# Moving the second weight scales behind the ternary weights and q's and k's lower halves in the first batch

## The chip, the cores and the metric

The kernel runs on one core of a Trainium2 chip. Its engines work side by side, each through its own list of instructions in order: TensorE (PE: matmul, PEld: the load of its stationary operand), VectorE (DVE), ScalarE (ACT), GpSimd (POOL) and SyncE (SP), which here only issues DMAs. They wait for each other through semaphores. The metric is the device time of one execution in microseconds (us); lower is better.

## The reference

For eight batches of 512 tokens of width 256 it computes

```
xn  = layernorm(x)
out = x + attention(xn) + ffn(xn)

attention: q, k, v = xn @ Wq, xn @ Wk, xn @ Wv      # 16 heads of 16
           each token sees itself and the 63 before it; softmax; @ Wo
ffn:       h = gelu(xn @ ternary(W_fc).T)            # 256 -> 1024
           h = layernorm(h) * ln_w + ln_b
           h @ ternary(W_proj).T                     # 1024 -> 256
ternary(W): gamma = mean(|W|) + 1e-6;  sign(W) * min(round(|W| / gamma), 1)
```

## The kernel before

Each float32 operand of a product is split into an upper and a lower float16 half, and a product takes three of the four half-by-half matmuls. ScalarE rounds a result out of PSUM to the upper half (`xt_upper`, `qk_upper`, `v_upper`, `weight_upper`, `gelu_upper`), VectorE subtracts that from the same result for the lower half (`xt_lower`, `qk_lower`, `v_lower`, `weight_lower`, `gelu_lower`). PSUM holds a ring of three `big` and a ring of two `small` buffers; a job of TensorE takes the next buffer of its ring, and waits until what stood there three (or two) jobs ago has been read.

The order of TensorE's jobs is a table of (batch, kind, number): `FIRST` (lines 266 to 290), then `PERIOD` twice, then `LAST`. Kinds that matter here: `wmax` and `spread` find the largest |weight| over all partitions and spread it to them, number 0 for Wq and Wk, number 1 for Wv, Wo and ln_w; `sums` adds |W_fc| (0) or |W_proj| (1) up; `warm` multiplies constants into a buffer that nobody reads; `xt` transposes xn; `qk` makes q (0) and k (1); `fc` makes a quarter of the hidden layer; `v`; `crow` multiplies ln_w and ln_b into the ternary W_proj; `sa` makes scores of one stretch of 64 tokens for their maxima; `gt` transposes the hidden layer, `st`, `pv`, `ct`, `wo` and `proj` are the rest of attention and of the second product.

The other engines' orders are written out as calls. For the first batch: on VectorE `largest(i)` and `scales(i)` turn the maxima into powers of two (`inv2`), `thresholds(i)` and `ternary(i)` make the ternary weights (`fc_t` for 0, `proj_t` for 1, two passes over 2048 columns each), `split_norm` splits ln_w and ln_b, `hidden_statistics` and `statistics` are the two layer norms, `copy_row` reads `crow`, `maximum` reduces the scores to `negmax`. On ScalarE `weight_upper(1)` needs `scales(1)`, and `weight_lower(1)` on VectorE needs `weight_upper(1)`. `ternary(1)` stands behind `weight_lower(1)` on VectorE. On TensorE `v` waits for Wv's lower half (line 1545), `crow` for `proj_t` (line 1669), and the scores stand behind `crow`. ScalarE also issues four DMAs that copy k's upper half into its stack (`load_upper_keys`, line 792), SP the other eight; `sa` waits for all twelve. The third score job takes the buffer of `v`, free after `v_lower`; the fourth and fifth those freed by the first two maxima; the transposes of batch 1 the one freed by the third.

Of the kernel before, what the change touches and what calls it, by code (L numbers as in the profile page):

```python
# [5 lines left out]
def attention_and_ternary_ffn(  # L6
# [30 lines left out]
    P = 128  # L37
# [22 lines left out]
    with ctx:  # L60
        def sb(name, shape, dt):
            return ctx.enter_context(nc.sbuf_tensor(name, shape, dt))

        def sem(name):
            return ctx.enter_context(nc.semaphore(name))
# [9 lines left out]
        wmax = sb("wmax", [4, 2], fp32)  # L75
# [21 lines left out]
        onehot = sb("onehot", [P, NP, W], bf16)  # L97
# [32 lines left out]
        flat = p_parts[:].rearrange("p a s u n -> p (a s u n)")  # L130
# [18 lines left out]
        big = [ctx.enter_context(nc.psum_tensor(f"big{i}", [P, 2, 512], fp32)) for i in range(3)]  # L149
# [81 lines left out]
        onehot_ready = sem("onehot_ready")  # L231
# [15 lines left out]
        def count(b, name, n):  # L247

            _, per, unit = PER[name]
            return (b * per + n) * unit  # L250

        def at(b, name, n):

            return PER[name][0], count(b, name, n)
# [6 lines left out]
        def sig(name):  # L261
            return PER[name][0], PER[name][2]

        FIRST = [(0, "wmax", 0), (0, "spread", 0), (0, "warm", 0), (0, "xt", 0), (0, "sums", 0), (0, "wmax", 1),
# [49 lines left out]
        ORDER = FIRST + [(p + ahead, kind, n) for p in range(2) for ahead, kind, n in PERIOD if p + ahead < NB] + LAST  # L316

# [4 lines left out]
        IN_BIG = ("xt", "qk", "v", "fc", "sa", "st", "gt")  # L322


        slot, before = {}, {}
        for ring, is_big in ((big, True), (small, False)):
            jobs = [j for j in ORDER if (j[1] in IN_BIG) == is_big and j[1] != "warm"]
            for i, j in enumerate(jobs):
                slot[j] = ring[i % len(ring)]
                before[j] = jobs[i - len(ring)] if i >= len(ring) else None  # L330

        def wait_slot(eng, job):

            if before[job]:
                b, kind, n = before[job]
                eng.wait_ge(*at(b, READ_OUT[kind], 2 * (n + 1) if kind == "gt" else n + 1))
# [369 lines left out]
        def _(act):  # L706
# [19 lines left out]
            @per_batch  # L726
            def qk_upper(b, i):
                act.wait_ge(*at(b, qk_done, i + 1))
                if b > 0:
                    act.wait_ge(*at((b - 1) // 2, stacks_loaded[(b - 1) % 2], 12))  # L730
                s.activation(qk_split[:, i, :, 0, :], slot[b, "qk", i][:], ACT.Copy).then_inc(*sig(qk_hi_ready))  # L731
# [12 lines left out]
            @per_batch  # L744
            def gelu(b, t):
                act.wait_ge(*at(b, fc_done, t + 1))
                if b > 0:
                    act.wait_ge(*at(b - 1, hidden_step, t + 1))
                s.activation(gel[:, t], slot[b, "fc", t][:].rearrange("p a n -> p (a n)"), ACT.Gelu).then_inc(  # L749
                    *sig(gelu_ready))  # L750
# [28 lines left out]
            def weight_upper(i):  # L779
                act.wait_ge(scales_ready, i + 1)  # L780
                for k in (2 * i, 2 * i + 1):
                    s.activation(w_hi[:, k], w_raw[:, k], ACT.Copy, scale=inv2[:, k:k + 1]).then_inc(w_hi_ready, 1)
# [21 lines left out]
            xt_upper(0)  # L804
            absolute(1)
            qk_upper(0, 0)
            weight_upper(1)
            qk_upper(0, 1)
            load_upper_keys()
            gelu(0, 0)  # L810
            gelu(0, 1)
            gelu(0, 2)
            gelu(0, 3)
            v_upper(0)
# [157 lines left out]
        def _(dve):  # L972
            v = nc.vector
# [25 lines left out]
            @per_batch  # L999
            def xt_lower(b):  # L1000
                dve.wait_ge(*at(b, xt_hi_ready, 1))
                v.tensor_tensor(xt_lo[:], slot[b, "xt", 0][:], xt_hi[:], ALU.subtract).then_inc(*sig(xt_ready))

            @per_batch
            def qk_lower(b, i):
                dve.wait_ge(*at(b, qk_hi_ready, i + 1))
                v.tensor_tensor(qk_split[:, i, :, 1, :], slot[b, "qk", i][:], qk_split[:, i, :, 0, :],
                                ALU.subtract).then_inc(*sig(qk_ready))
# [94 lines left out]
            def largest(i):  # L1103
                n = 2 + i
                dve.wait_ge(*at(0, wmax_done, i + 1))
                v.tensor_reduce(wmax[0:n, i:i + 1], slot[0, "wmax", i][0:n, 0:P], AX.X, ALU.max).then_inc(*sig(wmax_read))
                dve.wait_ge(*at(0, wmax_read, i + 1))
                v.tensor_scalar(diag[0:n, i, 0:n], ident[0:n, 0:n], wmax[0:n, i:i + 1], None, ALU.mult).then_inc(diag_ready, 1)
# [23 lines left out]
            def thresholds(i):  # L1132
                col = slice(5 + i, 6 + i)
                dve.wait_ge(*at(0, sums_done, i + 1))
                v.tensor_scalar(scaled[:, col], slot[0, "sums", i][:, 0:1], 1.0 / (D * HID), EPS, ALU.mult,
                                ALU.add).then_inc(dve_pre, 1)
                pre[0] += 1
                dve.wait_ge(dve_pre, pre[0])
                v.tensor_scalar(theta[:, i:i + 1], scaled[:, col], 0.5, None, ALU.mult)
                v.tensor_scalar(ntheta[:, i:i + 1], scaled[:, col], -0.5, None, ALU.mult).then_inc(*sig(theta_ready))  # L1140

            def ternary(i):
                raw, to = ((fc_raw, fc_t), (proj_raw, proj_t))[i]
                raw = raw.rearrange("p k n -> p (k n)")
                dve.wait_ge(*at(0, theta_ready, i + 1))
                v.tensor_scalar(below[:, i], raw, ntheta[:, i:i + 1], None, ALU.is_lt).then_inc(below_ready[i], 1)
                dve.wait_ge(below_ready[i], 1)
                v.scalar_tensor_tensor(out=to[:].rearrange("p k n -> p (k n)"), in0=raw, scalar=theta[:, i:i + 1],
                                       in1=below[:, i], op0=ALU.is_gt, op1=ALU.subtract).then_inc(ternary_ready[i], 1)
# [29 lines left out]
            weight_lower(0)  # L1179
            xt_lower(0)  # L1180
            thresholds(0)
            largest(1)
            ternary(0)
            scales(1)
            qk_lower(0, 0)
            thresholds(1)
            weight_lower(1)
            qk_lower(0, 1)
            split_norm()
            ternary(1)  # L1190
            hidden_statistics(0, 0)
# [309 lines left out]
        def _(pe):  # L1501
            mm = nc.tensor.matmul
            PARTS = ((0, 0), (0, 1), (1, 0))
            xt = (xt_hi, xt_lo)
# [1 line left out]
            gt = (g_hi, g_lo)  # L1506
            cts = (ct_hi, ct_lo)
            ps_hl = (p_hi, p_lo)
            WARM = (3, 5)

            def job(b, kind, n):
                if kind != "warm":
                    ps = slot[b, kind, n]
                    wait_slot(pe, (b, kind, n))
                if kind == "warm":

                    if n == 0:
                        pe.wait_ge(onehot_ready, 1)
                    flat = onehot[:].rearrange("p i q -> p (i q)")
                    for i in range(WARM[n]):  # L1520
                        mm(big[2][:, 1], flat[:, 0:P], flat, start=True, stop=True)
                elif kind == "xt":
                    pe.wait_ge(*at(b, xn_ready, 1))
                    for k in range(KD):
                        for t in range(NT):
# [3 lines left out]
                elif kind == "qk":  # L1529
# [4 lines left out]
                    for m in range(KD):  # L1534
                        i = 0
                        for k in range(KD):
                            for pw, px in PARTS:
                                last = mm(ps[:, m], wt[pw][:, n, k, m * P:(m + 1) * P], xt[px][:, k],  # L1538
                                          start=(i == 0), stop=(i == 3 * KD - 1))
                                i += 1  # L1540
                    last.then_inc(*sig(qk_done))
                elif kind == "v":
# [3 lines left out]
                    for t in range(NT):  # L1546
                        i = 0
                        for k in range(KD):
                            for px, pw in PARTS:
                                last = mm(ps[:, t // 2, (t % 2) * D:(t % 2 + 1) * D],  # L1550
                                          xt[px][:, k, t * P:(t + 1) * P], wt[pw][:, 2, k],
                                          start=(i == 0), stop=(i == 3 * KD - 1))
                                i += 1
                    last.then_inc(*sig(v_done))
                elif kind == "fc":
# [4 lines left out]
                    for a in range(2):  # L1560
                        i = 0
                        for k in range(KD):
                            for px in range(2):
                                last = mm(ps[:, a], xt[px][:, k, n * P:(n + 1) * P], fc_t[:, k, a * L:(a + 1) * L],  # L1564
                                          start=(i == 0), stop=(i == 2 * KD - 1))
# [21 lines left out]
                elif kind == "mt":  # L1587
                    pe.wait_ge(*at(b, max_ready, NJ))
                    n = 4 * NJ
# [7 lines left out]
                elif kind == "st":  # L1597
# [3 lines left out]
                    for u in range(2):  # L1601
                        rows = slice(u * W, (u + 1) * W)
                        mm(ps[:, u], mask_k[rows, 1 if n == 0 else 0], onehot[rows].rearrange("p i q -> p (i q)"),  # L1603
                           start=True, stop=False)
# [13 lines left out]
                elif kind == "proj":  # L1618
# [4 lines left out]
                    for i in range(NH):  # L1623
                        for pg in range(2):
                            last = mm(ps[:, 0:D], gt[pg][:, i, n * P:(n + 1) * P], proj_t[:, i],  # L1625
                                      start=(i == 0 and pg == 0), stop=(i == NH - 1 and pg == 1))
                    last.then_inc(*sig(proj_done))
                elif kind == "pv":
# [5 lines left out]
                    for i in range(NP):  # L1634
                        for k, (pp, pw) in enumerate(PARTS):
                            last = mm(ps[:, i * VC:(i + 1) * VC], ps_hl[pp][:, (b * NJ + n) % PB, i], vals[:, b % 2, pw, n // 2, i],  # L1636
                                      start=(k == 0), stop=(k == 2))
# [7 lines left out]
                elif kind == "wo":  # L1645
# [3 lines left out]
                    i = 0  # L1649
                    for u in range(2):  # L1650
                        for pc, pw in PARTS:
                            last = mm(ps[:, 0:D], cts[pc][:, u, n * P:(n + 1) * P], wt[pw][:, 3, u],  # L1652
                                      start=(i == 0), stop=(i == 5))
# [28 lines left out]
            for b, kind, n in ORDER:  # L1682
                job(b, kind, n)
# [39 lines left out]
```

## Time and profile before

| | us |
|---|---|
| median of 3 runs (lowest, highest) | 396.02 (395.78, 396.27) |
| the profiled execution's own time | 395.66 |
| its span, first to last instruction | 393.9 |
| lies around the span | 1.76 |

Durations below are of the profiled execution. The granted clock of TensorE is given as a share of its upper level, 2.4 GHz: 1.00 is that, 0.50 is 1.2 GHz. In a timeline each row has the start, the time, the engine, the line, the operation, what it writes and reads, and in brackets how long the engine was idle before and what ended that.

### The profile page before, as it was taken

Reading aid. Unit: us, or ns where it says so; the run is one execution under the profiler, and the core shown is the slowest. Engines: PE = TensorE matmul, PEld = TensorE weight load, DVE = VectorE, ACT = ScalarE, POOL = GpSimd, SP = SyncE. Lnnn points to the kernel's source line nnn. Section 1 sums busy time; section 2 is a strip of 40 time slices with the busy share of each in tenths; the row PEclk is TensorE's granted clock in tenths of the full one; section 3 lists DMA queues with packets and bytes.
Section 4 is the critical chain, followed back from the end, with each engine's and each line's share of the span. In section 5 each row is a group of like instructions: output and inputs, shape, how many; then the busy total and the mean of one; then the engine's idle time right before and its main releaser. Section 6 shows DMA issues by size and latency. Waiting matters only on the chain.

```text
span 393.9 us, 13464 instructions
## 1 busy us (share of the span) xinstructions
PE 371.4 (94%) x5798; PEld 266.0 (68%) x5798; DVE 321.0 (81%) x649; ACT 287.5 (73%) x329; POOL 231.7 (59%) x186
## 2 busy tenths in 40 slices
PE   1896899999999999999999999999999999999994
PEld 0344655876588776776587766776677775788873
DVE  3798988599969996899959997799959898998554
ACT  2656168978978698767977698767886698768871
POOL 7901025866685547755575448755576548679871
PEclk9899699999999999999999999999999999999999
DMA  8578029501932087022920177022921176003002
GB/s 283 160 91 95 2 47 165 83 3 33 153 37 52 15 151 109 2 65 46 188 28 27 41 149 109 4 63 46 189 27 30 39 107 100 2 17 81 30 20 78
DMA packets 30684, 29.22 MB, mean 74 GB/s; under 512 B 5664, under 2 KB 29280, under 8 KB 30624
## 3 DMA queue, kind: packets, MB, share of 16 engines
q1 hardware_dynamic: 30048, 27.83, 38.7%
q10 hardware_dynamic: 576, 0.52, 1.3%
q8 instruction: 46, 0.75, 0.9%
q14 instruction: 14, 0.11, 0.1%
HBM read 7.35 MB, written 4.19 MB: 29 GB/s over the span
## 4 chain that ended last, share of the span: by engine, by line
PE 85%; DVE 6%; ACT 4%; DMA 1%; POOL 1%; ACTq 1%; issue 1%; POOLq 1%
PE small L1625 15%; PE big L1564 13%; PE small L1636 10%; PE big L1538 9%; PE big L1615 7%; PE big L1550 6%; PE big L1603 5%; PE big L1578 5%; PE small L1652 5%; PE big L1608 4%; PE big L1584 3%; PE big L1526 2%; PE small L1642 2%; DMA x_in<-in_x 1%; DVE negmax L1026 1%; ACT qk_split L731 1%
## 5 line engine op out<-in xcount | busy, mean ns | idle before, releaser
L578 POOL TENSOR_TENSOR p_parts<-probs,p_parts 128x1024 f16<-128x1024 f32 x64 | 136.3, 2134 | 112.6 <-ACT p_parts L762 112.6
L761 ACT ACTIVATE probs<-big,exp_scale 128x1024 f32<-128x1024 f32 x64 | 71.5, 1117 | 22.8 <-PE big L1608 20.7
L1026 DVE TENSOR_REDUCE negmax<-big 128x8 f32<-128x1024 f32 x64 | 77.5, 1222 | 4.8 <-PE big L1584 3.4
L762 ACT ACTIVATE p_parts<-big,exp_scale 128x1024 f16<-128x1024 f32 x64 | 71.4, 1115 | 0.0
L1625 PE MATMUL small<-proj_t,g_hi 128*128 128x256 f16 x256 | 57.7, 273 | 0.0
L1625 PE MATMUL small<-proj_t,g_lo 128*128 128x256 f16 x256 | 57.5, 272 | 0.0
L776 ACT ACTIVATE g_hi<-big,lnw_s 128x512 f16<-128x512 f32 x64 | 39.8, 690 | 16.4 <-PE big L1615 16.4
L1564 PE MATMUL big<-fc_t,xt_hi 128*128 128x512 f16 x128 | 48.5, 379 | 2.2 <-ACT gel L749 1.2
L1564 PE MATMUL big<-fc_t,xt_lo 128*128 128x512 f16 x128 | 48.5, 379 | 0.0
L1020 DVE SCALAR_TENSOR_TENSOR g_lo<-big,lnw_s,g_hi 128x512 f16<-128x512 f32 x64 | 46.5, 745 | 1.7 <-ACT g_hi L776 1.3
L1062 DVE SCALAR_TENSOR_TENSOR y_bufs<-small,rs,res 128x256 f32<-128x256 f32 x32 | 15.5, 483 | 29.9 <-PE small L1625 26.8
L1073 DVE TENSOR_TENSOR ctxn<-small,rden 64x128 f32<-64x128 f32 x128 | 36.9, 289 | 3.1
L749 ACT ACTIVATE gel<-big 128x1024 f32<-128x1024 f32 x32 | 32.5, 1026 | 8.0 <-PE big L1564 7.7
L1615 PE MATMUL big<-ident,gel 128*128 128x128 f32 x256 | 32.8, 276 | 0.0
L1578 PE MATMUL big<-mask_q,onehot 64*64 64x512 bf16 x256 | 26.9, 409 | 3.8 <-issue 2.2
L731 ACT ACTIVATE qk_split<-big 128x1024 f16<-128x1024 f32 x16 | 16.4, 1023 | 18.1 <-PE big L1538 17.6
L1608 PEld LDWEIGHTS big<-q_stack,k_stack 50*128 50x128 f16 x1024 | 23.9, 94 | 7.6
L1615 PEld LDWEIGHTS big<-ident,gel 128*128 128x128 f32 x256 | 28.0, 140 | 1.4 <-DVE g_lo L1020 0.2
L559 POOL TENSOR_TENSOR res<-x_in,csum 128x1024 f32<-128x1024 f32 x8 | 18.8, 2353 | 17.1 <-issue 17.1
L1584 PEld LDWEIGHTS big<-k_stack,q_stack 48*64 48x64 f16 x1024 | 23.0, 110 | 6.9 <-issue 1.0
L1625 PEld LDWEIGHTS small<-proj_t,g_hi 128*128 128x128 f16 x256 | 25.0, 98 | 3.6
L1625 PEld LDWEIGHTS small<-proj_t,g_lo 128*128 128x128 f16 x256 | 25.0, 98 | 2.7
(133 smaller groups left out, 810.0 us busy)
## 6 DMA issues: line engine op xcount, KB each, us to landing
q_stack<-qk_split SPq DMA_DIRECT2D x48, 128.0 KB, 4.3
k_stack<-qk_split SPq DMA_DIRECT2D x44, 128.0 KB, 6.3
x_in<-in_x SPq DMA_DIRECT2D x8, 512.0 KB, 5.7
out<-y_bufs SPq DMA_DIRECT2D x32, 128.0 KB, 2.8
v_odd<-v_even SPq DMA_DIRECT2D x16, 132.0 KB, 2.5
v_odd<-v_even SPq DMA_DIRECT2D x16, 99.0 KB, 2.2
gel<-in_w_fc SPq DMA_DIRECT2D x1, 1024.0 KB, 6.5
y_bufs<-in_w_proj SPq DMA_DIRECT2D x1, 1024.0 KB, 8.3
```

The costliest lines, as they stand in the source:

```text
L578: g.tensor_tensor(p_lo[:, (b * NJ + j) % PB], probs[:, (b * NJ + j) % PB], p_hi[:, (b * NJ + j) % PB], ALU.subtract).then_inc(*sig(p_lo_re ...
L761: s.activation(probs[:, (b * NJ + j) % PB].rearrange("p i (u q) -> p u i q", u=2), st, ACT.Exp, scale=exp_scale[:, 0:1]).then_inc(*sig(exp ...
L762: s.activation(p_hi[:, (b * NJ + j) % PB].rearrange("p i (u q) -> p u i q", u=2), st, ACT.Exp, scale=exp_scale[:, 0:1]).then_inc(*sig(p_hi ...
L776: s.activation(g_hi[:, i], slot[b, "gt", i // 2][:, i % 2], ACT.Copy, scale=lnw_s[:, i:i + 1]).then_inc(*sig(g_hi_ready))
L1020: v.scalar_tensor_tensor(out=g_lo[:, i], in0=slot[b, "gt", i // 2][:, i % 2], scalar=lnw_s[:, i:i + 1], in1=g_hi[:, i], op0=ALU.mult, op1= ...
L1026: v.tensor_reduce(negmax[:, :, j], slot[b, "sa", j][:].rearrange("p a (u k) -> p (a u) k", k=P), AX.X, ALU.max, negate=True).then_inc(*sig ...
L1564: last = mm(ps[:, a], xt[px][:, k, n * P:(n + 1) * P], fc_t[:, k, a * L:(a + 1) * L], start=(i == 0), stop=(i == 2 * KD - 1))
L1578: mm(ps[a * W:(a + 1) * W, u], onehot[rows, a], mask_q[rows, 1 if n == 0 else 0].rearrange("p u k -> p (u k)"), start=True, stop=False)
L1608: last = mm(ps[:, u, i * W:(i + 1) * W], k_stack[rows, b % 2, i, n * W:n * W + P], q_stack[rows, b % 2, i, n], start=False, stop=(i == NP ...
L1615: last = nc.tensor.transpose(ps[:, a, t * P:(t + 1) * P], gel[:, t, (2 * n + a) * P:(2 * n + a + 1) * P], ident[:])
L1625: last = mm(ps[:, 0:D], gt[pg][:, i, n * P:(n + 1) * P], proj_t[:, i], start=(i == 0 and pg == 0), stop=(i == NH - 1 and pg == 1))
L1636: last = mm(ps[:, i * VC:(i + 1) * VC], ps_hl[pp][:, (b * NJ + n) % PB, i], vals[:, b % 2, pw, n // 2, i], start=(k == 0), stop=(k == 2))
```

## The change

Four edits, all in the first batch:

- TensorE: both `warm` jobs (3 and 5 matmuls of constants) are gone. `spread` 1 moves from in front of k's products to behind the second quarter of the hidden layer, and `sums` 1 now stands in front of k's products alone.
- VectorE: `ternary(0)` and both `qk_lower` come before `largest(1)`, `scales(1)`, `thresholds(1)` and `weight_lower(1)`.
- ScalarE: `weight_upper(1)` moves from between q's and k's upper halves to behind the second gelu.
- The lines that kept `warm` out of the ring are dropped.

```
-        FIRST = [(0, "wmax", 0), (0, "spread", 0), (0, "warm", 0), (0, "xt", 0), (0, "sums", 0), (0, "wmax", 1),
-                 (0, "warm", 1), (0, "qk", 0), (0, "spread", 1), (0, "sums", 1), (0, "qk", 1), (0, "fc", 0),
-                 (0, "fc", 1), (0, "fc", 2), (0, "fc", 3), (0, "v", 0), (0, "crow", 0), (0, "sa", 0), (0, "sa", 1),
+        FIRST = [(0, "wmax", 0), (0, "spread", 0), (0, "xt", 0), (0, "sums", 0), (0, "wmax", 1),
+                 (0, "qk", 0), (0, "sums", 1), (0, "qk", 1), (0, "fc", 0), (0, "fc", 1), (0, "spread", 1),
+                 (0, "fc", 2), (0, "fc", 3), (0, "v", 0), (0, "crow", 0), (0, "sa", 0), (0, "sa", 1),
...
             qk_upper(0, 0)
-            weight_upper(1)
             qk_upper(0, 1)
             load_upper_keys()
             gelu(0, 0)
             gelu(0, 1)
+            weight_upper(1)
...
             thresholds(0)
+            ternary(0)
+            qk_lower(0, 0)
+            qk_lower(0, 1)
             largest(1)
-            ternary(0)
             scales(1)
-            qk_lower(0, 0)
             thresholds(1)
             weight_lower(1)
-            qk_lower(0, 1)
             split_norm()
             ternary(1)
...
-                if kind == "warm":
-
-                    if n == 0:
-                        pe.wait_ge(onehot_ready, 1)
-                    flat = onehot[:].rearrange("p i q -> p (i q)")
-                    for i in range(WARM[n]):
-                        mm(big[2][:, 1], flat[:, 0:P], flat, start=True, stop=True)
```

ScalarE's order in the first batch, from |W_proj| to the gelus (line 782 is `weight_upper`, 731 `qk_upper`, 799 the DMAs of k's upper half, 749 gelu):

```order
 L789 ACTIVATE scratch<-y_bufs 128x2048
-L731 ACTIVATE qk_split<-big 128x2x512
+L731 ACTIVATE qk_split<-big 128x2x512 x2
+L799 DMA k_stack<-qk_split 16x8x512 x4
+L749 ACT_TABLE_LOAD
+L749 ACTIVATE gel<-big 128x1024 x2
 L782 ACTIVATE w_hi<-probs,inv 128x512 x2
-L731 ACTIVATE qk_split<-big 128x2x512
-L799 DMA k_stack<-qk_split 16x8x512 x4
-L749 ACT_TABLE_LOAD
-L749 ACTIVATE gel<-big 128x1024 x4
+L749 ACTIVATE gel<-big 128x1024 x2
```

The two instructions of `weight_upper(1)` now stand behind the second upper half, four DMA issues, a table load and two gelus. The number of instructions on ScalarE is the same.

VectorE's order from the first thresholds on (line 1146 and 1148 are `ternary`, 1007 `qk_lower`, 1106 and 1108 `largest(1)`):

```order
 L1140 TENSOR_SCALAR ntheta<-scaled 128x1
+L1146 TENSOR_SCALAR p_parts<-gel,ntheta 128x2048
+L1148 SCALAR_TENSOR_TENSOR fc_t<-gel,theta,p_parts 128x2048
+L1007 TENSOR_TENSOR qk_split<-big,qk_split 128x2x512 x2
 L1106 TENSOR_REDUCE wmax<-small 3x1
 L1108 TENSOR_SCALAR diag<-ident,wmax 3x3
-L1146 TENSOR_SCALAR p_parts<-gel,ntheta 128x2048
-L1148 SCALAR_TENSOR_TENSOR fc_t<-gel,theta,p_parts 128x2048
```

The largest weights of Wv, Wo and ln_w are now found only after k's lower half. What follows on VectorE after the change (line 1129 is `weight_lower(1)`, 1154 to 1158 `split_norm`, the last two `ternary(1)`):

```order
L1140 TENSOR_SCALAR ntheta<-scaled 128x1
L1129 SCALAR_TENSOR_TENSOR w_lo<-probs,inv,w_hi 128x512 x2
L1154 CAST lnv_parts<-lnv 128x16
L1155 TENSOR_TENSOR lnv_left<-lnv,lnv_parts 128x16
L1156 CAST lnv_parts<-lnv_left 128x16
L1157 TENSOR_TENSOR lnv_left<-lnv_left,lnv_parts 128x16
L1158 CAST lnv_parts<-lnv_left 128x16
L1146 TENSOR_SCALAR p_parts<-y_bufs,ntheta 128x2048
L1148 SCALAR_TENSOR_TENSOR proj_t<-y_bufs,theta,p_parts 128x2048
```

From `weight_lower(1)` to `ternary(1)` the order is as before, but for the k half that stood behind the second of its rows.

## Rows read from the trace of the kernel before

**Rows 1.** A stretch: its length, busy PE, PEld, DVE, ACT, POOL, clock, DMA share, GB/s.

```profile
60.00:375.00 315.00, 314.69 (x5195) 230.32 (x5193) 263.33 (x538) 250.55 (x284) 202.97 (x148) 1.00 0.40 68
```

**Rows 2.** Chain that ended last, 39 to 45 us: start, time, what.

```profile
39.07 3.41 DVE negmax L1026 x3
...
42.52 1.97 PE big L1526 x8
```

**Rows 3.** Timeline of ACT, 12 to 33 us.

```profile
12.47 1.32 ACT L782 ACTIVATE w_hi<-probs,inv 128x512 f16<-128x512 f32 x2
...
22.59 1.33 ACT L782 ACTIVATE w_hi<-probs,inv 128x512 f16<-128x512 f32 x2 [1.07 <-DVE inv L1118]
23.83 1.00 ACT L731 ACTIVATE qk_split<-big 128x1024 f16<-128x1024 f32 x1
24.92 2.73 ACTq L799 DMA_DIRECT2D k_stack<-qk_split  x4
27.68 1.28 ACT L749 ACT_TABLE_LOAD   x1 [2.85 <-issue]
28.98 2.85 ACT L749 ACTIVATE gel<-big 128x1024 f32<-128x1024 f32 x3
31.99 1.02 ACT L749 ACTIVATE gel<-big 128x1024 f32<-128x1024 f32 x1 [0.16 <-PE big L1564]
```

**Rows 4.** Timeline of PE and PEld, 10 to 50 us.

```profile
10.72 1.57 PEld L1526 LDWEIGHTS big<-ident,xn 128*128 128x128 f32 x8 [0.97 <-ACT xn L715]
...
18.49 0.63 PE L1538 MATMUL big<-xt_hi,w_hi 128*128 128x512 f16 x1
18.92 0.63 PE L1538 MATMUL big<-xt_lo,w_hi 128*128 128x512 f16 x1
...
20.39 0.38 PE L1661 MATMUL small<-diag,ones 3*128 3x3 f32 x2
20.70 0.38 PE L1665 MATMUL small<-red,ones 128*128 128x1 f32 x2
...
23.10 0.38 PE L1538 MATMUL big<-xt_lo,w_hi 128*128 128x512 f16 x1
23.31 0.38 PE L1538 MATMUL big<-xt_hi,w_lo 128*128 128x512 f16 x1
...
37.21 0.41 PE L1578 MATMUL big<-mask_q,onehot 64*64 64x512 bf16 x4 [2.22 <-issue]
...
48.15 1.09 PE L1615 MATMUL big<-ident,gel 128*128 128x128 f32 x8
```

**Rows 5.** Timeline of DVE, 13 to 37 us.

```profile
13.21 1.50 DVE L1129 SCALAR_TENSOR_TENSOR w_lo<-probs,inv,w_hi 128x512 f16<-128x512 f32 x2 [1.82 <-ACT w_hi L782]
14.73 1.23 DVE L1002 TENSOR_TENSOR xt_lo<-big,xt_hi 128x1024 f16<-128x1024 f32 x1
...
16.18 0.27 DVE L1106 TENSOR_REDUCE wmax<-small 3x1 f32<-3x128 f32 x1
...
19.72 2.35 DVE L1148 SCALAR_TENSOR_TENSOR fc_t<-gel,theta,p_parts 128x2048 f16<-128x2048 f32 x1
...
25.62 1.22 DVE L1007 TENSOR_TENSOR qk_split<-big,qk_split 128x1024 f16<-128x1024 f32 x1
26.76 0.17 DVE L1154 CAST lnv_parts<-lnv 128x16 bf16<-128x16 f32 x1
...
28.99 2.35 DVE L1148 SCALAR_TENSOR_TENSOR proj_t<-y_bufs,theta,p_parts 128x2048 f16<-128x2048 f32 x1
...
35.67 1.23 DVE L1013 TENSOR_TENSOR v_even<-big,v_even 128x1024 f16<-128x1024 f32 x1 [1.42 <-ACT v_even L740]
```

**Rows 6.** Three stretches, columns as in rows 1.

```profile
16.80:19.20 2.40, 2.40 (x7) 0.89 (x6) 2.40 (x2) 0.00 (x0) 2.34 (x2) 0.50 0.58 200
24.80:34.40 9.60, 8.42 (x51) 4.79 (x50) 9.24 (x20) 5.20 (x6) 0.00 (x0) 1.00 1.16 117
39.90:46.70 6.80, 6.32 (x89) 4.37 (x90) 5.95 (x6) 1.02 (x1) 0.00 (x0) 0.51 0.01 2
```

More of the change, by code:

```diff
@@ L326, in attention_and_ternary_ffn @@
         for ring, is_big in ((big, True), (small, False)):
-            jobs = [j for j in ORDER if (j[1] in IN_BIG) == is_big and j[1] != "warm"]
+            jobs = [j for j in ORDER if (j[1] in IN_BIG) == is_big]
             for i, j in enumerate(jobs):
@@ L1508, in _ @@
             ps_hl = (p_hi, p_lo)
-            WARM = (3, 5)
             def job(b, kind, n):
-                if kind != "warm":
-                    ps = slot[b, kind, n]
-                    wait_slot(pe, (b, kind, n))
-                if kind == "warm":
-                    if n == 0:
-                        pe.wait_ge(onehot_ready, 1)
-                    flat = onehot[:].rearrange("p i q -> p (i q)")
-                    for i in range(WARM[n]):
-                        mm(big[2][:, 1], flat[:, 0:P], flat, start=True, stop=True)
-                elif kind == "xt":
+                ps = slot[b, kind, n]
+                wait_slot(pe, (b, kind, n))
+                if kind == "xt":
                     pe.wait_ge(*at(b, xn_ready, 1))
```

## The prediction

> **What bounds the kernel now.** I read the busy time by stretches first. From 60 to 375 us TensorE is busy for 314.69 of 315 us [rows 1]: there is no idle time in which a later start could be made up, so the end moves by whatever moves the start of that stretch. All four edits lie before 60 us, and their worth is what they do to it.
>
> The chain of waits comes second. At 39 us it is on VectorE, in the first three maxima, and only behind them come the transposes of batch 1 at 42.52 us, which take the PSUM buffer that the third maximum frees [rows 2]. In front of the maxima VectorE has v's lower half, a statistic and the row sums, one behind the other from 35.67 on [rows 5]. So in this stage VectorE sets the pace, and the question is when it reaches `v_lower`. The timelines of ScalarE, TensorE and VectorE come third [rows 3 to 5]; they give that.
>
> **The change part by part.** The sum follows one path: k's products, ScalarE, `weight_lower(1)`, `ternary(1)`, `v_lower`, the maxima.
>
> *TensorE and k's upper half.* `spread` 1 leaves the front of k's products: it starts at 20.39 and `sums` 1 at 20.70, so 0.31 us goes [rows 4]. k's last product starts at 23.31 and takes 0.38; less 0.31 it ends at 23.38. With `weight_upper(1)` (1.33 us at 22.59) out of its way, ScalarE takes the result some hundredths later, at about 23.42 instead of 23.83 [rows 3, 4]: a gain of 0.41.
>
> *VectorE in front of that.* `ternary(0)` needs no products and ends at 22.07 before (19.72 + 2.35) [rows 5]; now it starts earlier by `largest(1)`, so it ends no later, and the hidden layer's first products, which need it, start one product's pace (23.31 - 23.10 = 0.21) behind k's last, at about 23.2 [rows 4]. That gives nothing and costs nothing. k's lower half starts when its upper half is there, 23.42 + 1.00 = 24.45 instead of 25.62, and ends at 25.67. `largest(1)` follows, two short instructions of which the first took 0.27 [rows 5], and is done at about 26.2; `spread` 1 stands behind the second quarter of the hidden layer (16 products of 0.215, until 26.7), so it waits for nothing. From the end of `fc_t` at 22.07 to `weight_upper(1)` at 22.59 the scales took 0.5 us [rows 3, 5]; with `spread` 1 itself, 0.4, they are ready near 27.7.
>
> *ScalarE.* This is where the time goes. From 23.42 + 1.00 on ScalarE does what it did: four DMA issues (2.73), a table load (1.28), then gelus. The first gelu comes at 28.98 - 0.41 = 28.57. Three gelus take 2.85 and one 1.02, so the next follows after (2.85 - 1.02) / 2 = 0.915 [rows 3]; the place of the third gelu, 28.57 + 1.83 = 30.40, is now that of `weight_upper(1)`. Its scales have been there for 2.7 us by then, so it waits only for its turn: 30.40 instead of 22.59.
>
> *VectorE behind it.* How long from the start of the upper halves to the end of the lower ones is shown by the first pair of weights: 12.47 to 13.21 + 1.50 = 14.71, that is 2.24 us [rows 3, 5]. So `weight_lower(1)` ends at 32.64, and `split_norm` starts there, or at 32.6, since neighbours on VectorE overlap by some hundredths. Before, it started at 26.76 [rows 5]: 5.8 us later. VectorE has nothing else in its list from the thresholds at about 28.4 to the first upper half at 31.1; it stands idle there. Then `split_norm`, `ternary(1)`, `hidden_statistics(0, 0)` and `statistics(1)` follow each other as before without a gap. Before, VectorE then waited 1.42 us for v's upper half [rows 5]. v now needs Wv's lower half, which is there at about 31.9, about when the last quarter of the hidden layer ended before (gelu at 31.99 [rows 3]); VectorE reaches `v_lower` only at 40.1, so that idle time is used up, and 5.8 - 1.4 = 4.4 us remains. `v_lower` starts at 35.67 + 4.4 = 40.1 and the transposes of batch 1 at 46.9.
>
> *What is queued behind.* `crow` needs `proj_t`, which ends at 28.99 + 2.35 + 5.8 = 37.1 [rows 5]; the scores stand behind `crow`, so they start near 37.8 instead of 37.21 [rows 4]. The first maximum comes at about 39.0 + 4.4 = 43.4 [rows 2], so this 0.6 us costs nothing.
>
> *The constant products.* The first three stand in front of transposes that wait 0.97 us for xn, until 10.72 [rows 4]; the five others stand in front of q's products, which wait for xt's lower half until 14.73 + 1.23 = 15.96 [rows 5]. Taking them away frees no time. What they could change is the clock: q's products run at a granted clock of 0.50 (1.2 GHz) from 16.8 to 19.2 with them there [rows 6], so they do not buy the upper level for q. I take 0, and the bounds are these. A product's pace is 0.43 at the low level (18.49 to 18.92) and 0.21 at the high one [rows 4]. Some 8 of the 24 products of q and k are slow before; were the other 16 slow too, they would cost 16 x 0.21 = 3.4 more; were the low stretch gone, 8 x 0.21 = 1.7 would be saved. The Trainium skill ("TensorE: Matmul & The Clock Gate", "Part 1: The HAM clock gate") says that the clock is low by default and activity raises it, at a moment that varies from run to run. By that rule the eight products might count, and their loss would put the time toward the upper bound; the trace shows q low although they ran, and does not bear that out.
>
> *The clock in the new wait.* TensorE runs at 0.51 from 39.9 to 46.7 after the wait for the scores [rows 6]. After the change it stands idle longer before it resumes, so the low level will be there again. Should it end a little earlier relative to the work, it gains little, since there the maxima set the pace; I take -0.1, with -0.9 as the end below (eight transposes take 1.97 at the low level and 1.09 at the high one [rows 2, 4]) and +2.5 above (q's twelve products of batch 1 at the low level, 12 x 0.21).
>
> The sum: -0.41 is in the 30.40 already; +5.8 - 1.4 - 0.1 = +4.3 us. The profiled execution took 395.66, 1.76 more than its span and 0.36 less than the median of the runs, 396.02. So 395.66 + 4.3 = 400.0 for such an execution, and 400.3 beside the median.
>
> **The rivals.**
>
> *The stacks were the bound (faster).* Before, TensorE waits 2.22 us until 37.21 for the stacks of q and k [rows 4]. k's lower half is ready 1.2 us earlier, so its two DMAs are issued 1.2 us earlier; if the scores then started at 36.0 and all followed, the time would be 394.8. Against it: the DMA engines are full from 24.8 to 34.4 (share 1.16) [rows 6], so an earlier issue lands hardly earlier; and `crow` needs `proj_t`, which would have to be ready by the 35.0 at which that wait begins. It decides only if `weight_upper(1)` gets its turn 4.4 us before the 30.40, at 26.0 us or sooner, when ScalarE is issuing DMAs.
>
> *The delay is hidden (no change).* The 5.8 us on VectorE would have to meet idle time beyond the 1.42. Between 39 and 60 us TensorE has idle time, but it waits there for VectorE itself. 396.0.
>
> *The clock stays low longer.* Without the constant products, or after the longer wait, 12 to 16 products more at 1.2 GHz on top of the delay: 402.8 to 403.7. For it: the low stretches at 16.8 and 39.9 [rows 6]; against it: both came with the products there.
>
> *The clock rises earlier.* With the wait longer, the transposes of batch 1 could fall behind the rise: -0.9, 399.4.
>
> **How the numbers follow.** The forecast 0.72, at 400.3; the clock rising earlier 0.12; the clock low longer 0.09; no change 0.03; the stacks 0.04. What a measurement of this kernel can tell from no change is about 0.2%, or 0.8 us. Slower by more: 0.72 + 0.12 + 0.09 = 0.93; within: 0.03; faster: 0.04. The forecast's own range is 4.3 with 0.6 on either side for the order of terms read to some hundredths and for `weight_upper(1)` running among gelus, 399.6 to 401.0. Reaching to the clock cases on both sides gives 398.6 (both gains in the clock, 0.9 and part of the 1.7) to 402.0 (part of the 2.5).
>
> **What would show it.** Right: `weight_upper(1)` near 30.4 us behind two gelus; VectorE idle for some 2.7 us before `weight_lower(1)`; `proj_t` ending near 37.1; `v_lower` near 40.1 with no wait for v's upper half; the transposes of batch 1 near 46.9; from 60 us on all as before. k's upper half at 23.4 shows the small gain. Wrong: `weight_upper(1)` before 27 us, scores that start at 36 with maxima right behind them, or TensorE idle time beyond 60 us that shrinks.

## The result, and the profile after

The changed kernel takes 400.46 us (three runs, 399.89 to 400.74) against 396.02: 1.0114 times as long, 95% interval 1.0100 to 1.0127. It was forecast at 400.3 and is slower by 4.4 us. The profiled execution took 399.89, its span is 398.1 us, 4.2 more than before.

ScalarE's timeline first (start, time, engine, line, operation; in brackets the idle time before and what ended it). It answers to [rows 3].

```profile
22.77 1.02 ACT L731 ACTIVATE qk_split<-big 128x1024 f16<-128x1024 f32 x1 [1.70 <-PE big L1529]
23.88 2.70 ACTq L799 DMA_DIRECT2D k_stack<-qk_split  x4
26.61 1.28 ACT L749 ACT_TABLE_LOAD   x1 [2.81 <-issue]
27.90 1.94 ACT L749 ACTIVATE gel<-big 128x1024 f32<-128x1024 f32 x2
29.73 1.33 ACT L782 ACTIVATE w_hi<-probs,inv 128x512 f16<-128x512 f32 x2
```

`weight_upper(1)` has no bracket: it waits for nothing but its turn, 29.73 instead of 22.59. VectorE's timeline, against [rows 5]:

```profile
23.83 1.22 DVE L1007 TENSOR_TENSOR qk_split<-big,qk_split 128x1024 f16<-128x1024 f32 x1 [1.50 <-ACT qk_split L731]
...
26.54 0.16 DVE L1113 TENSOR_SCALAR scaled<-small 128x3 f32<-128x3 f32 x1 [1.04 <-PE small L1652]
...
27.66 0.14 DVE L1140 TENSOR_SCALAR ntheta<-scaled 128x1 f32<-128x1 f32 x1
30.48 1.41 DVE L1129 SCALAR_TENSOR_TENSOR w_lo<-probs,inv,w_hi 128x512 f16<-128x512 f32 x2 [2.67 <-ACT w_hi L782]
31.81 0.17 DVE L1154 CAST lnv_parts<-lnv 128x16 bf16<-128x16 f32 x1
...
34.04 2.35 DVE L1148 SCALAR_TENSOR_TENSOR proj_t<-y_bufs,theta,p_parts 128x2048 f16<-128x2048 f32 x1
...
39.23 1.20 DVE L1013 TENSOR_TENSOR v_even<-big,v_even 128x1024 f16<-128x1024 f32 x1
...
42.51 5.75 DVE L1026 TENSOR_REDUCE negmax<-big 128x8 f32<-128x1024 f32 x5
...
394.20 0.48 DVE L1090 SCALAR_TENSOR_TENSOR y_bufs<-small,attn_scale,y_bufs 128x256 f32<-128x256 f32 x1 [0.17 <-PE small L1643]
```

The idle 2.67 us in front of `weight_lower(1)` is new, `split_norm` starts 5.05 us later than before, and the 1.42 us in front of `v_lower` are gone. TensorE's timeline, against [rows 4]:

```profile
15.91 0.61 PE L1529 MATMUL big<-xt_hi,w_hi 128*128 128x512 f16 x1 [2.51 <-DVE xt_lo L1002]
...
17.59 0.63 PE L1529 MATMUL big<-xt_lo,w_hi 128*128 128x512 f16 x1
18.02 0.63 PE L1529 MATMUL big<-xt_hi,w_lo 128*128 128x512 f16 x1
...
18.77 0.38 PE L1529 MATMUL big<-xt_lo,w_hi 128*128 128x512 f16 x1
18.98 0.38 PE L1529 MATMUL big<-xt_hi,w_lo 128*128 128x512 f16 x1
...
36.54 0.57 PE L1663 MATMUL small<-lnv_parts,proj_t 128*128 128x6 bf16 x16 [2.38 <-DVE proj_t L1148]
37.04 0.41 PE L1569 MATMUL big<-mask_q,onehot 64*64 64x512 bf16 x4
...
46.05 1.97 PE L1517 MATMUL big<-ident,xn 128*128 128x128 f32 x8
```

`crow` now waits for `proj_t`, and the scores start right behind it at 37.04; before, they waited for the stacks and started at 37.21 [rows 4]. The transposes of batch 1 start 3.53 us later than 42.52 [rows 2]. The stretch from 60 us on (columns as in rows 1), and a short one at q's products:

```profile
60.00:379.00 319.00, 317.37 (x5229) 232.22 (x5228) 266.68 (x542) 254.37 (x290) 203.21 (x148) 1.00 0.40 69
16.00:18.40 2.40, 2.40 (x6) 0.79 (x7) 2.33 (x4) 0.49 (x2) 2.29 (x3) 1.00 0.71 195
```

TensorE idles 1.63 us of 319 there, where it idled 0.31 of 315 [rows 1]: two waits that lay in front of 60 us have moved behind it, and nothing is caught up. They are 0.63 and 0.69 us long and came at 58.12 and 59.44 before; now:

```profile
61.65 0.39 PE L1594 MATMUL big<-onehot,mask_k 64*128 64x512 bf16 x2 [0.63 <-DVE qk_split L1007]
...
62.97 0.39 PE L1555 MATMUL big<-fc_t,xt_hi 128*128 128x512 f16 x1 [0.69 <-DVE g_lo L1020]
```

VectorE's last instruction shows the same from the other end; before it read

```profile
390.68 0.48 DVE L1090 SCALAR_TENSOR_TENSOR y_bufs<-small,attn_scale,y_bufs 128x256 f32<-128x256 f32 x1 [0.17 <-PE small L1652]
```

so it comes 3.52 us later. What is lost by 46 us is carried through 350 us unchanged. The other 0.7 us of this span lie behind that instruction, in the way out of the last results (3.4 us after its end, 2.7 before). That tail was 2.2 to 3.6 us in the other profiles of both orders, so this part is no effect of the change that these runs show; why it varies stays open.

### The profile page after: what moved, and what is told of

It is laid out like the page before. It is cut to its first block, busy times and chain, and to the rows that moved or that the text cites. A ratio compares the mean times of both kernels' runs of the same rounds, so it can differ in the third digit from the quotient of the medians.

```text
span 398.1 us, 13448 instructions
## 1 busy us (share of the span) xinstructions
PE 369.5 (93%) x5790; PEld 265.1 (67%) x5790; DVE 319.5 (80%) x649; ACT 287.2 (72%) x329; POOL 231.4 (58%) x186
## 4 chain that ended last, share of the span: by engine, by line
PE 84%; DVE 6%; ACT 4%; issue 1%; POOL 1%; DMA 1%; ACTq 1%; POOLq 1%
PE small L1616 14%; PE big L1555 12%; PE big L1529 11%; PE small L1627 10%; PE big L1606 7%; PE big L1594 5%; PE big L1541 5%; PE small L1643 5%; PE big L1569 4%; PE big L1599 4%; PE big L1575 3%; PE big L1517 2%; PE small L1633 2%; DVE negmax L1026 1%; DMA x_in<-in_x 1%
## 5 line engine op out<-in xcount | busy, mean ns | idle before, releaser
L1529 PE MATMUL big<-xt_hi,w_hi 128*128 128x512 f16 x64 | 24.9, 389 | 2.6 <-DVE xt_lo L1002 2.5
```

## The experiments

Theory: `weight_upper(1)`'s turn on ScalarE, behind four DMA issues, a table load and two gelus, makes VectorE late. Rivals: that the late scales do it (VectorE's reordering), that the constant products do, that it is hidden or lies elsewhere. Each run is compared with the kernel before on the same chip (396.02 us beside the first profile, 395.48 to 395.65 beside the others).

| kernel | k's upper half | `v_lower` | between | transposes | against before, us (ratio's interval) |
|---|---|---|---|---|---|
| before | 23.83 | 35.67 | 11.84 | 42.52 | |
| after, first profile | 22.77 | 39.23 | 16.46 | 46.05 | +4.4 (1.0100 to 1.0127) |
| after, again | 23.58 | 40.02 | 16.44 | 46.84 | +3.8 (1.0089 to 1.0115) |
| after, constants back | 21.55 | 38.00 | 16.45 | 44.81 | +2.8 (1.0059 to 1.0092) |
| before, only the upper half late | 22.02 | 38.38 | 16.36 | 45.20 | +2.9 (1.0062 to 1.0096) |
| after, upper half ahead of gelus | 23.47 | 37.34 | 13.87 | 44.16 | +1.7 (1.0030 to 1.0069) |
| after, k's DMAs by SyncE | 24.37 | 38.24 | 13.87 | 45.06 | +2.2 (1.0037 to 1.0066) |
| after, idle time filled | 23.64 | 37.47 | 13.83 | 44.30 | +1.5 (1.0034 to 1.0060) |
| before, constants gone | 24.64 | 36.57 | 11.93 | 43.42 | +0.5 (1.0003 to 1.0029) |
| before, `v_lower`'s wait filled | 23.80 | 35.58 | 11.78 | 40.25 | -2.4 (0.9928 to 0.9953) |
| that with 7 constants | 23.78 | 35.55 | 11.77 | 40.22 | -2.7 (0.9922 to 0.9946) |

The times of the first four columns are starts in one profile each; the last is the difference of medians (the ratio gives values up to 0.3 us from it).

**Before, with the upper half late and the scales early.** VectorE's scales stay where they were; only ScalarE's order changes, and `weight_lower(1)` goes behind k's lower half.

```
             qk_upper(0, 0)
-            weight_upper(1)
             qk_upper(0, 1)
             load_upper_keys()
             gelu(0, 0)
             gelu(0, 1)
+            weight_upper(1)
...
             thresholds(1)
-            weight_lower(1)
             qk_lower(0, 1)
+            weight_lower(1)
             split_norm()
```

> The kernel before, with weight_upper(1) behind the second gelu on ScalarE, and on VectorE weight_lower(1) behind k's lower half so that it doesn't hold that up; the second scales stay early (ready at about 22.6 us). Theory (the turn on ScalarE is what costs): weight_upper(1) at about 30.7 us, weight_lower(1) ending near 32.9, 4.4 to 4.7 us slower than before, about 400.4 to 400.7. Rival (the late scales cost): they are early here, so the time is near 396.

Measured: 398.43 against 395.48, +2.9 us. VectorE's timeline:

```profile
22.32 0.18 DVE L1118 RECIPROCAL inv<-pow 128x3 f32<-128x3 f32 x1
...
29.64 1.41 DVE L1129 SCALAR_TENSOR_TENSOR w_lo<-probs,inv,w_hi 128x512 f16<-128x512 f32 x2 [4.18 <-ACT w_hi L782]
...
38.38 1.20 DVE L1013 TENSOR_TENSOR v_even<-big,v_even 128x1024 f16<-128x1024 f32 x1
```

The scales are there at 22.5 and VectorE still waits until 29.64, 4.18 us of it idle. From k's upper half to `v_lower` it takes 16.36 us, as the whole change does within 0.1. So the turn on ScalarE alone makes the whole delay, and the late scales add nothing to it. The size was missed by 1.5 to 1.8: here k's upper half came at 22.02, 1.8 earlier than in before, because q's products ran at the high pace from the start and `weight_upper(1)` no longer stood in front of it. That is followed up with the constants below.

**After, with the upper half ahead of the gelus.**

```
             load_upper_keys()
+            weight_upper(1)
             gelu(0, 0)
             gelu(0, 1)
-            weight_upper(1)
```

> The changed kernel with weight_upper(1) in front of the gelus' table load instead of behind the second gelu; the scales stay late. Theory: it starts when its scales are there, 27.15 instead of 29.73, weight_lower(1) ends 2.6 us sooner and so does the end: about 397.8, of the 4.4 us 1.8 left. Rival (the gelus come 1.9 us later, and v with them, so nothing is won): about 400.4.

Measured: 397.17 against 395.48. ScalarE's timeline:

```profile
23.47 1.02 ACT L731 ACTIVATE qk_split<-big 128x1024 f16<-128x1024 f32 x1 [1.70 <-PE big L1529]
...
27.85 1.33 ACT L782 ACTIVATE w_hi<-probs,inv 128x512 f16<-128x512 f32 x2 [3.35 <-DVE inv L1118]
29.20 1.28 ACT L749 ACT_TABLE_LOAD   x1
```

Here it does wait for the scales, at 27.85, and the way to `v_lower` is 2.6 us shorter. The table load and two gelus (1.28 + 1.94 = 3.2) were the larger part of the turn; what is left is the scales' new place.

**After, with k's DMAs issued by SyncE.**

```
             load_stack(0, 0, 1)
+            load_stack(0, 1, 0)
             load_stack(0, 1, 1)
...
             qk_upper(0, 1)
-            load_upper_keys()
             gelu(0, 0)
```

> The changed kernel with the four DMAs of k's upper half issued by SP, behind those of q, instead of by ScalarE. Theory (the turn on ScalarE): 2.7 us of issues go from ScalarE, weight_upper(1) still behind two gelus but at about 27.2 us, when its scales come; about 397.8. Rival (the stacks): the twelve DMAs now go through one queue, the scores start at 39 us or later and the gain is lost: 399 or more.

Measured: 397.70 against 395.48. ScalarE's timeline:

```profile
24.37 1.02 ACT L732 ACTIVATE qk_split<-big 128x1024 f16<-128x1024 f32 x1 [1.99 <-PE big L1529]
25.41 1.28 ACT L750 ACT_TABLE_LOAD   x1
...
28.74 1.33 ACT L783 ACTIVATE w_hi<-probs,inv 128x512 f16<-128x512 f32 x2
```

The table load follows k's upper half at once, where in the changed kernel 2.70 us of issuing lay between. 13.87 us to `v_lower` again: taking the issues out of ScalarE's list gives 2.6 us, as expected, although the transfers themselves go on without it (8.6 us from issue to landing in the changed kernel, in the median). The rival is out: the scores start only at 38.14 here, and the first maximum follows at 41.52, right behind `copy_row`, without waiting for them.

**After, with the idle time filled.** VectorE keeps its late weights, but the work behind them that doesn't need them goes in front.

```
             thresholds(1)
-            weight_lower(1)
             split_norm()
+            statistics(1)
+            weight_lower(1)
             ternary(1)
             hidden_statistics(0, 0)
-            statistics(1)
             v_lower(0)
```

> The changed kernel with split_norm (0.9 us) and statistics(1) (1.8 us) moved into the 2.67 us in which VectorE waits for weight_upper(1); ScalarE's and TensorE's orders as changed. Theory (the cost is VectorE's idle time there, because it is VectorE that sets the pace): v_lower comes 2.6 us sooner after the gelus' table load and the time falls by as much, from +4.0 to about +1.4 us against before. Rival (the lateness of weight_upper(1) costs by itself, through v's products and the row sums): weight_upper(1) comes as late as before, so the time stays at +4.

Measured: 397.10 against 395.56. VectorE's timeline:

```profile
28.60 0.16 DVE L1154 CAST lnv_parts<-lnv 128x16 bf16<-128x16 f32 x1
...
29.51 1.40 DVE L991 BATCH_NORM_STATS2 bn<-x_in 128x6 f32<-128x256 f32 x4
...
31.35 1.41 DVE L1129 SCALAR_TENSOR_TENSOR w_lo<-probs,inv,w_hi 128x512 f16<-128x512 f32 x2
...
37.47 1.21 DVE L1013 TENSOR_TENSOR v_even<-big,v_even 128x1024 f16<-128x1024 f32 x1
```

No idle time is left in front of `weight_lower(1)`, and `v_lower` comes 13.83 us behind k's upper half. ScalarE's order is untouched, so 2.6 us of the cost is VectorE's idle time, and not something further on. The 2.0 us that stay above before's 11.84, here and in the two kernels above, lie by the rows in the scales and thresholds that now stand behind k's lower half: hidden while the turn on ScalarE is late, next in line once it isn't. In all three kernels VectorE works without a break from k's lower half to `v_lower`, but for 1.04 us of waiting for `spread` 1, which stands behind the second quarter of the hidden layer (in the changed kernel the row at 26.54). So the three edits meet one and the same bound: each takes away the idle time of 2.67 us, and none measures by itself what was moved (3.2 and 2.7 us on ScalarE). Moving `spread` 1 forward was not tried.

**Before, with the constant products gone.**

```
-        FIRST = [(0, "wmax", 0), (0, "spread", 0), (0, "warm", 0), (0, "xt", 0), (0, "sums", 0), (0, "wmax", 1),
-                 (0, "warm", 1), (0, "qk", 0), (0, "spread", 1), (0, "sums", 1), (0, "qk", 1), (0, "fc", 0),
+        FIRST = [(0, "wmax", 0), (0, "spread", 0), (0, "xt", 0), (0, "sums", 0), (0, "wmax", 1),
+                 (0, "qk", 0), (0, "spread", 1), (0, "sums", 1), (0, "qk", 1), (0, "fc", 0),
```

> The kernel before with its eight constant products gone and nothing else changed. Theory (they free no time and do not hold the clock for q): the same time as before within 0.2% (0.8 us); q's first products at a pace of 0.43 us as before, k's upper half within 0.5 us of 23.83. Rival (their loss keeps the clock low for longer): q's and k's products at 0.43 us to the end, k's upper half 0.9 to 3.4 us later and the end later by as much, 396.9 to 399.4.

Measured: 395.96 (twelve runs, 395.00 to 398.09) against 395.48; ratio 1.0016, interval 1.0003 to 1.0029. TensorE's timeline of its profile, an execution of 397.16:

```profile
20.33 0.63 PE L1538 MATMUL big<-xt_lo,w_hi 128*128 128x512 f16 x1
20.76 0.61 PE L1538 MATMUL big<-xt_hi,w_lo 128*128 128x512 f16 x1
```

All twelve products of q run at the low pace, four more than in before; k's upper half comes 0.81 later, more than the 0.5 that the theory allowed, and k's products run at the high pace, against the rival. By the interval the constants are worth 0.1 to 1.1 us in the order of before: little, and only just clear of nothing.

**After, unchanged and with the constants back.** The second puts both `warm` jobs (3 and 5 products) back where they were; its diff is the reverse of the `warm` lines of the change. Both on one chip.

> The changed kernel once more, beside the kernels of this call. The earlier ratio, 1.0114, gives +4.4 us. Theory: between +3.5 (the path through ScalarE alone, as in the first profile of it) and +4.8, according to when the clock rises in q's products; `v_lower` some 15.2 us behind the gelus' table load is the same in every run of it, 26.61 to 39.23 in the first: 12.6 us.

> The changed kernel with its eight constant products put back. Theory (taking them away costs some 0.6 us in the median, as it did in the kernel before, since with them q's products sometimes run at 2.4 GHz from the start): 0.3 to 1.0 us under the changed kernel, about +3.7 us against before. Rival (they do nothing, as I predicted): the same as the changed kernel within 0.3 us.

(The 15.2 us in the first of these was a slip: from the table load to `v_lower` it is 39.23 - 26.61 = 12.62 in the first profile, and 40.02 - 27.41 = 12.61 in this one.) Measured: 399.49 (399.33 to 400.12) without the constants, 398.41 (397.67 to 399.77) with them, 395.65 for before. The kernel with constants, TensorE and ScalarE:

```profile
13.30 1.83 PE L1522 MATMUL big<-onehot 128*128 128x512 bf16 x5
16.03 0.39 PE L1539 MATMUL big<-xt_hi,w_hi 128*128 128x512 f16 x1 [0.90 <-DVE xt_lo L1002]
16.25 0.38 PE L1539 MATMUL big<-xt_lo,w_hi 128*128 128x512 f16 x1
```

```profile
21.55 1.02 ACT L731 ACTIVATE qk_split<-big 128x1024 f16<-128x1024 f32 x1 [1.70 <-PE big L1539]
...
28.50 1.33 ACT L782 ACTIVATE w_hi<-probs,inv 128x512 f16<-128x512 f32 x2
```

q starts at the high pace (0.22 us from product to product), and k's upper half comes 2.03 us earlier than in the other. Over the profiles of this study: all six without constants start q at the low pace, for 6 to 12 products; of the five with them, four start it at the high one, and before alone does not. The medians differ by 1.1 us, a little more than expected, with intervals that overlap a little: likely, and in the direction of before's 0.5, but not settled to some tenths.

**Before, with the wait for v's upper half filled.** The experiments point to VectorE's 1.42 us of [rows 5] as the place where something can be had, without any part of the change.

```
             statistics(1)
-            v_lower(0)
             hidden_statistics(0, 1)
-            copy_row()
+            v_lower(0)
             maximum(0, 0)
...
             maximum(0, 4)
+            copy_row()
             xt_lower(1)
```

> The kernel before with two calls of VectorE moved: hidden_statistics(0, 1) in front of v_lower(0), into its 1.42 us of waiting, and copy_row() behind the fifth maximum. Theory (VectorE sets the pace between 35 and 43 us): the first maximum comes at 37.7, when the first scores are there, instead of 38.98, so 1.3 us faster. Rival (the scores' DMAs or the products of batch 1 set it): within 0.3 us of before.

> The kernel of before_gap_filled with seven constant products instead of five in front of q's. Theory (constants close in front of q let q start at the high level in more executions): 0.2 to 0.8 us faster than before_gap_filled. Rival (seven at the low level take 3.1 us and run into q's start): no gain, or 0.2 us slower.

Measured: 393.24 against 395.65, 2.4 us faster than before, and 6.2 than the change on the same chip; with seven constants in place of five, 392.94, whose interval overlaps with that of the first: the two can't be told apart. VectorE and TensorE of the first:

```profile
35.58 1.23 DVE L1013 TENSOR_TENSOR v_even<-big,v_even 128x1024 f16<-128x1024 f32 x1 [0.19 <-ACT v_even L740]
36.72 5.74 DVE L1026 TENSOR_REDUCE negmax<-big 128x8 f32<-128x1024 f32 x5
...
42.57 0.88 DVE L1167 TENSOR_SCALAR mean_term<-ident,ccol 128x128 f32<-128x128 f32 x4
```

```profile
35.44 0.41 PE L1578 MATMUL big<-mask_q,onehot 64*64 64x512 bf16 x4 [0.54 <-issue]
...
40.25 1.09 PE L1526 MATMUL big<-ident,xn 128*128 128x128 f32 x8 [0.49 <-DVE negmax L1026]
```

and the transposes with seven constants:

```profile
40.22 1.97 PE L1526 MATMUL big<-ident,xn 128*128 128x128 f32 x8 [0.49 <-DVE negmax L1026]
```

Half of the gain is the idle time, now taken by `hidden_statistics`; the rest is `copy_row`, whose instructions took 0.15 and 0.87 us in before and went from in front of the maxima to behind them. The transposes start 2.27 us earlier than 42.52 [rows 2], which is the whole gain of this profile. The expectation fell short because it let the first maximum wait until 37.7 for the scores, which started at 37.21 in before [rows 4]. Here they start at 35.44: q was fast, its DMAs were issued earlier, and SyncE's two for k, issued at the same time as in before (26.84 and 26.87), took 7.2 us to land in place of 8.9 (medians). SyncE's row of before:

```profile
21.54 3.87 SPq L375 DMA_DIRECT2D q_stack<-qk_split  x6
```

and SyncE's and ScalarE's of this one:

```profile
19.83 5.42 SPq L375 DMA_DIRECT2D q_stack<-qk_split  x6
```

```profile
18.78 1.02 ACT L731 ACTIVATE qk_split<-big 128x1024 f16<-128x1024 f32 x1 [2.22 <-PE big L1538]
22.56 1.33 ACT L782 ACTIVATE w_hi<-probs,inv 128x512 f16<-128x512 f32 x2 [2.75 <-DVE inv L1118]
23.80 1.00 ACT L731 ACTIVATE qk_split<-big 128x1024 f16<-128x1024 f32 x1
```

With the scores at 37.21 the first maximum could start at about 37.7 only, and some 1.3 of the 2.3 us would be left: an estimate from the rows of before, since no profile has a slow q in this order.

The eight transposes took 1.09 us in the one and 1.97 in the other, and q's products of batch 1 start at 46.90 and 46.87: the clock at this place is worth nothing that these runs show, because the maxima set the pace.

## Why the prediction was right, and which of its steps was not

- *That nothing is made up behind 60 us*: right. 3.53 us at the transposes, 3.52 at VectorE's last instruction.
- *ScalarE's turn and VectorE's wait*: right in every part. From the start of k's upper half to `weight_upper(1)` the prediction counted 30.40 - 23.42 = 6.98 us, measured 6.96; to `split_norm` 9.18, measured 9.04; to `v_lower` 16.7, measured 16.46. The idle time was forecast at 2.7 and is 2.67. Three different edits, two on ScalarE and one on VectorE, each took this idle time away and 2.6 us off the way. (23.42 + 1.00 is 24.42, not the 24.45 of the prediction; nothing hangs on it.)
- *The scores cost nothing by starting late*: right. They start at 37.04 (forecast 37.8), 5.5 us ahead of the first maximum; the rival of the stacks as the bound is out, since scores 0.17 us earlier than before gained nothing. They could become one where VectorE's idle time is filled and q is slow (the estimate in the last experiment).
- *`spread` 1 "waits for nothing"*: TensorE does not, but VectorE waits 1.04 us for it. The scales are there at 27.12 all the same (forecast 27.7), 2.6 us ahead of `weight_upper(1)`, so this costs nothing in the changed kernel.
- *The constants cost nothing*: this step failed. "They do not buy the upper level for q" was read off the only profile of five in which they didn't. The Trainium skill ("TensorE: Matmul & The Clock Gate", "Part 1: The HAM clock gate") says that how many products are cold differs from run to run of one kernel, and warns against fitting to one count; the prediction named that rule and set it aside for the trace's one execution. The runs bear the rule out: 6 slow products in one profile of the changed kernel, 9 in the next. By the medians the loss of the constants is worth about 0.5 us in before's order and about 1.1 in the new one, where the prediction took 0.
- *The main term, +4.3*: too large against a before whose q varies too. With the constants back, the other edits cost 2.8 us by the medians (2.3 to 3.6 by the interval). The reason shows in two profiles. In the order of before a fast q buys nothing on this path: with q's upper half already at 18.78, ScalarE takes `weight_upper(1)` next, waits for the scales until 22.56, and k's upper half comes at 23.80, as in the profile with a slow q. (The scales come that late because `ternary(0)` stands in front of them on VectorE, and its first pass took 3.06 us there, in the changed order 1.29; the last section has the reason.) In the changed order k's upper half follows q and k directly: 21.55 with a fast q, 22.77 to 23.58 with a slow one. So the change frees k's upper half from the scales, by up to 2.3 us, and takes 4.6 in return on the way to `v_lower` (16.45 - 11.84); without the constants, 1.2 to 2.0 us of what was freed is lost to the slow products. The forecast held one value, 23.42, for what takes several.
- The two errors have opposite signs, and so the sum came out near the measured time. In the first profile the path moved by 3.5 us only, and 0.7 of the span's 4.2 is its tail; the second time the kernel came to +3.8. That the forecast lies 0.2 us from the median is in part luck; the sign and the mechanism are not.
- *The clock at the transposes, -0.1*: they ran at the low level as before (1.97), so the 0.1 was not gained; it is of no weight.

## What to carry to other kernels

An instruction that is moved to a later place on one engine waits for everything in front of it there, the issuing of DMAs and the load of a table included: add these up from the timeline before asking whether its operand is ready. On the path's engine look for an idle stretch and for work in front of it that nobody needs soon; moving that work into or behind the stretch gave 2.4 us here, without a change to any instruction. What such a move gains ends at the next bound: three different edits all gave the same 2.6 us. And a state of the clock that one profile shows at one place is one throw: give it both values in the sum.

## What the runs showed of the hardware that was not expected

- The granted clock of a short stretch can mislead: from 16.00 to 18.40 the changed kernel's row says 1.00, while its products come 0.43 us apart, the pace of the low level. There the pace of the products is what to read.
- Eight constant products (ten in one kernel), done when q's start comes (in the changed kernel with constants the last five end at 15.13, q starts at 16.03), go with a q at the high level in four profiles of five. In these four TensorE was idle for 0.50 to 1.31 us in front of q; in before, where q started at the low level, for 1.74. Whether that is the reason was not tried.
- In these rows VectorE and GpSimd hold each other up, and who starts first goes on: in the changed kernel `ternary(0)`'s first pass started at 16.20 and took 1.29, and GpSimd's fill of a stack from 16.46 on took 2.99 instead of 2.02. In before the fill started at 16.58 and took 2.02, and the same pass, from 16.62 on, 3.06. The second pass of `ternary(0)`, beside the fill in the changed kernel, took 2.35 as in before. The Trainium skill ("SBUF — State Buffer", "SBUF: two separate sides") describes such a lock on a shared port; these rows agree with it.
